# Attention's groups written out on every engine, and a GpSimd loop over eight tiles with copied indices in the experts' stage

## What was changed

Two parts. In attention, `every_period` calls all 16 groups one after the other on every engine; TensorE's program is as before. In the experts' stage, GpSimd's program becomes the loop over eight tiles that the other engines use (first and last eight tiles written out, seven turns between). For each gather and each scatter it first copies the tile's two indices of each partition (one for each half of 128 rows) into a small tile (`src` or `dst`), waits for that copy, and gives the indirect DMAs the small tile.

```diff
--- before.py
+++ after.py
@@ -631,13 +631,10 @@
 
         block = ctx.enter_context(nc.Block())
 
-        def every_period(eng, period):
-
-            period(0, 0, 0, "first")
-            with eng.Fori(0, GROUPS // 2 - 1) as i:
-                period(2 * i + 1, 1, i, "inner")
-                period(2 * i + 2, 0, i + 1, "inner")
-            period(GROUPS - 1, 1, GROUPS // 2 - 1, "last")
+        def every_period(period):
+
+            for g in range(GROUPS):
+                period(g, g % 2, g // 2, "first" if g == 0 else "last" if g == GROUPS - 1 else "inner")
 
         def items(s, where):
 
...
@@ -1297,7 +1293,11 @@
         pXT = ctx.enter_context(nc.psum_tensor("pXT", [P, 2, KC, TS], F16))
         pGU = [ctx.enter_context(nc.psum_tensor(f"pGU{u}", [P, 2, FC, TS], F32)) for u in range(2)]
         pY = ctx.enter_context(nc.psum_tensor("pY", [P, HALVES, D], F32))
+        src = [sb(f"src{r}", [P, HALVES], I32) for r in range(GI)]
+        dst = [sb(f"dst{r}", [P, HALVES], I32) for r in range(GI)]
         idx_loaded = sem("idx_loaded")
+        src_picked = sem("src_picked")
+        dst_picked = sem("dst_picked")
         gathered = [sem(f"gathered{r}") for r in range(XG)]
         scattered = [sem(f"scattered{r}") for r in range(YR)]
         passed = sem("passed")
@@ -1372,30 +1372,37 @@
 
         @block.gpsimd
         def _(pool):
-            def gather(n):
-                r = n % XG
-                if n >= XG:
+            def gather(n, r, k):
+                if not below(n, XG):
                     wait_alone(pool, xT_done, n - XG + 1, passed)
+                nc.gpsimd.tensor_copy(src[r][:, :], idx[:, bass.ds(n * HALVES, HALVES), 0]).then_inc(src_picked, 1)
+                wait_alone(pool, src_picked, n + 1, passed)
                 for h in range(HALVES):
                     nc.gpsimd.indirect_dma_start(xg[r][:, h, :], None, xn_d,
-                                                 bass.IndirectOffsetOnAxis(idx[:, HALVES * n + h, 0:1].bitcast(U32), 0),
+                                                 bass.IndirectOffsetOnAxis(src[r][:, h:h + 1].bitcast(U32), 0),
                                                  bounds_check=TOK - 1).then_inc(gathered[r], 16)
 
-            def scatter(n):
+            def scatter(n, r, k):
                 pool.wait_ge(y_copied, n + 1)
+                nc.gpsimd.tensor_copy(dst[r][:, :], idx[:, bass.ds(n * HALVES, HALVES), 1]).then_inc(dst_picked, 1)
+                wait_alone(pool, dst_picked, n + 1, passed)
                 for h in range(HALVES):
-                    nc.gpsimd.indirect_dma_start(y_d, bass.IndirectOffsetOnAxis(idx[:, HALVES * n + h, 1:2].bitcast(U32), 0),
-                                                 y[n % YR][:, h, :], None, bounds_check=2 * TOK - 1,
-                                                 oob_is_err=False).then_inc(scattered[n % YR], 16)
+                    nc.gpsimd.indirect_dma_start(y_d, bass.IndirectOffsetOnAxis(dst[r][:, h:h + 1].bitcast(U32), 0),
+                                                 y[r % YR][:, h, :], None, bounds_check=2 * TOK - 1,
+                                                 oob_is_err=False).then_inc(scattered[r % YR], 16)
+
+            def step(n, r, k):
+                if not last_ones(n, AHEAD):
+                    gather(n + AHEAD, (r + AHEAD) % GI, k + (r + AHEAD) // GI)
+                if not below(n, BEHIND):
+                    scatter(n - BEHIND, (r - BEHIND) % GI, k + (r - BEHIND) // GI)
 
             pool.wait_ge(idx_loaded, 16)
             for n in range(AHEAD):
-                gather(n)
-            for n in range(SLOT_TILES + BEHIND):
-                if n + AHEAD < SLOT_TILES:
-                    gather(n + AHEAD)
-                if n >= BEHIND:
-                    scatter(n - BEHIND)
+                gather(n, n, 0)
+            every_tile(pool, step)
+            for n in range(SLOT_TILES - BEHIND, SLOT_TILES):
+                scatter(n, n % GI, n // GI)
             for r in range(YR):
                 pool.wait_ge(scattered[r], 16 * HALVES * SLOT_TILES // YR)
```

More of the change, by code:

```diff
@@ L755, in period @@
                             store(g + rel, n)
-            every_period(sp, period)
+            every_period(period)
             for kind, n in after_last():
@@ L829, in _ @@
             pool.wait_ge(j_made, 1)
-            every_period(pool, period)
+            every_period(period)
             for q in range(SENDS):
@@ L891, in period @@
                             fold(g + rel, n, last_unit(g, rel, n, where))
-            every_period(dve, period)
+            every_period(period)
             number_tiles(dve)
@@ L936, in period @@
                             shift_copy(g + rel, n, *in_ring(g, kind, rel, n, where))
-            every_period(act, period)
+            every_period(period)
             for kind, n in after_last():
@@ L1046, in period @@
                             shift_transpose(g + rel, n, *in_ring(g, kind, rel, n, where))
-            for g in range(GROUPS):
-                period(g, g % 2, g // 2, "first" if g == 0 else "last" if g == GROUPS - 1 else "inner")
+            every_period(period)
             for s in range(NSTEP - LAG, NSTEP):
```

## The program it belongs to

```python
def layer(x, w_qkv, w_o, gate_w, gate_up_proj, down_proj):      # x: (4, 2048, 256)
    xn = layernorm(x)                                           # no weights
    # attention: 16 heads of 16, causal, scores / 16, float32
    q, k, v = per_head(xn @ w_qkv)
    attn = softmax(where(causal, q @ k.T / sqrt(256), -1e30)) @ v @ w_o
    # experts: 8, two for each token
    p = softmax(xn @ gate_w.T); w, e = top_k(p, 2); w = w / sum(w)
    gate, up = split(xn @ gate_up_proj[e])                      # 256 -> 2 x 256
    ffn = sum_over_two(w * ((silu(gate) * up) @ down_proj[e]))
    return x + attn + ffn
```

## Where the time went without the edit

| what | value |
|---|---|
| time, median of 3 runs | 2225.32 us (2217.92 to 2229.64) |
| profiled execution: time, span | 2224.43 us, 2222.7 us |
| PE busy | 1967.8 us (89%) |
| DVE busy | 1661.1 us (75%) |
| ACT busy | 1537.0 us (69%) |
| POOL busy | 835.6 us (38%) |
| 1720 to 2120 us: PE, DVE, ACT, POOL busy | 380.36, 150.44, 215.59, 289.07 us |

### One profiled run, no edit

How to read it: one execution, slowest core, us unless ns; L and a number is a source line. 1 busy time by engine, 2 the same in 40 slices (tenths; PEclk the granted TensorE clock), 3 DMA queues, 4 the chain that set the end, 5 groups by cost and what they waited for, 6 DMA issues and landing times. The chain is left out here.

```text
span 2222.7 us, 60190 instructions
## 1 busy us (share of the span) xinstructions
PE 1967.8 (89%) x20524; PEld 902.8 (41%) x20525; DVE 1661.1 (75%) x2067; ACT 1537.0 (69%) x3224; POOL 835.6 (38%) x1285
## 2 busy tenths in 40 slices
PE   5997489999999999999999999999999799999950
PEld 3664123333233233232333323323332488888840
DVE  6665999999899898789879989879995234434347
ACT  2443078888788888788878878878888555555520
POOL 4222023332323324133232332413333477777740
PEclk9999589999999999899989999989999899999985
DMA  5998222120330302303123030230300446555549
GB/s 171 312 310 262 55 48 33 39 64 7 62 60 12 64 12 57 64 7 64 21 48 62 10 64 12 57 64 7 64 7 10 115 132 178 164 165 171 157 145 351
DMA packets 136779, 205.86 MB, mean 93 GB/s; under 512 B 24165, under 2 KB 94318, under 8 KB 134512
## 3 DMA queue, kind: packets, MB, share of 16 engines
q1 hardware_dynamic: 110192, 158.69, 27.1%
q0 software_dynamic: 17920, 35.82, 5.5%
q10 hardware_dynamic: 8448, 8.39, 1.1%
HBM read 125.46 MB, written 78.92 MB: 92 GB/s over the span
## 5 line engine op out<-in xcount | busy, mean ns | idle before, releaser
L930 ACT ACTIVATE prob<-pS 128x512 f32<-128x512 f32 (+3 forms) x2560 | 1207.9, 533 | 222.4 <-PE pS L987 174.6
L863 DVE TENSOR_REDUCE part_max<-pM 128x2 f32<-128x1024 f32 (+1 forms) x1024 | 1162.9, 1187 | 139.0 <-PE pM L959 127.3
L1008 PE MATMUL pO<-prob,v_op 128*32 128x256 f32 (+1 forms) x9216 | 726.9, 388 | 25.5 <-ACT oT_sb L909 24.5
L987 PE MATMUL pS<-q_op,k_op 50*128 50x512 f16 (+3 forms) x2560 | 526.4, 362 | 42.2 <-ACT prob L930 40.7
L959 PE MATMUL pM<-k_op,q_op 48*128 48x512 f16 (+3 forms) x2560 | 492.6, 363 | 41.9 <-DVE part_max L863 28.2
L818 POOL TENSOR_SCALAR_AFFINE_SELECT prob<-prob 128x512 f32<-128x512 f32 x256 | 163.9, 640 | 625.0 <-ACT prob L930 624.2
L987 PEld LDWEIGHTS pS<-q_op,k_op 50*128 50x128 f16 x2560 | 143.8, 93 | 557.1 <-ACT prob L930 490.7
L1008 PEld LDWEIGHTS pO<-prob,v_op 128*32 128x32 f32 x9216 | 185.2, 109 | 348.0 <-issue 179.4
L1497 PE MATMUL pGU<-xgT,w_gu 128*128 128x256 f16 x1728 | 203.0, 275 | 2.6 <-ACT xgT L1408 2.4
L1497 PEld LDWEIGHTS pGU<-xgT,w_gu 128*128 x1728 | 169.3, 98 | 32.8 <-issue 4.5
L789 POOL DMA_INDIRECT slot_d<-token_now,slot_now x128 | 133.9, 1046 | 113.6 <-POOL token_now L787 53.7
(11 more groups left out here) (160 smaller groups left out, 1368.9 us busy)
## 6 DMA issues: line engine op xcount, KB each, us to landing
split_d<-parts SPq DMA_DIRECT2D x64, 256.0 KB, 5.0
v_d<-v_sb SPq DMA_DIRECT2D x16, 1024.0 KB, 5.0
v_op<-v_d SPq DMA_DIRECT2D x16, 1024.0 KB, 5.0
ys<-y_d SPq DMA_DIRECT2D x32, 512.0 KB, 11.0
q_op<-split_d SPq DMA_DIRECT2D x96, 128.0 KB
k_op<-split_d SPq DMA_DIRECT2D x96, 128.0 KB
x_sb<-in_L_attn_x SPq DMA_DIRECT2D x16, 512.0 KB, 6.3
stage<-in_L_ffn_gate_up_proj SPq DMA_DIRECT2D x32, 256.0 KB, 5.1
```

The lines of the kernel that those rows point to most:

```text
L863: nc.vector.tensor_reduce(part_max[c % 2][:, :, pairs[0], qt % QT, slot], pM[bank][:, :, 0:w], AX.X, ALU.max).then_inc(bank_read[bank], 1)
L930: nc.scalar.activation(prob[s % RING][:, h, w0:CH], pS[score_bank(GH * s + h)][:, w0:CH], ACT.Exp, scale=kappa).then_inc(exp_done, 1)
L987: nc.tensor.matmul(pS[score_bank(GH * s + h)][:, w0:CH], k_op[u][rows, i, kt * P:(kt + 1) * P], q_op[u][rows, i, c * CH + w0:(c + 1) * CH] ...
L1008: last = nc.tensor.matmul(pO[h * VW:(h + 1) * VW, w0:w1], v_op[u][:, kt, h, :], prob[s % RING][:, h, w0:w1], start=kt == 0 and x == 0, sto ...
```

## Timing with the edit

Slower: a run takes 4.2% more time than it did.

| | before | after |
|---|---|---|
| median time | 2224.56 us | 2319.26 us |
| range of the runs | 2217.92 to 2230.1 us | 2313.6 to 2323.2 us |
| span of the profiled execution | 2222.7 us | 2310.1 us |

The ratio is 1.0422, with a 95% interval of 1.0404 to 1.0439: the kernel became 94.7 us slower.

A forecast was written before the change was run, and what follows sets the result against it. The prediction took GpSimd to bound the experts' stage, and ScalarE and TensorE to pace each other in attention. It summed 2225 + 108 (copies) + 8 (loop) - 14 (attention) = 2327 us and predicted 2325 us, range 2275 to 2365 us.

The forecast's parts named there:

- That GpSimd bounds the experts' stage: Experts' stage: the other engines keep pace with GpSimd, so whatever is added to its tile of 5.3 to 5.5 us lengthens the stage.
- The price of a copy: Experts' stage, GpSimd: 0.19 + 0.86 us replace 0.30 us before each DMA pair, 1.5 us a tile, 108 us for 72 tiles.
- its strongest opposite: Experts' stage: copy and wait hide behind 0.30 us of issue, attention's gain alone stays, 2208 us; over 0.5% faster: chance 0.05.
- The loop on GpSimd: Experts' stage: seven loop turns at an estimated 3 us each, partly inside the existing wait, add 8 us.
- The gain in attention: Attention: written-out code removes ScalarE's six loop-end stops of 2.7 to 3.0 us, 16.6 us in all; 14 us come back.

## Review

### Why the prediction was right, and where its terms were off

The main cause of the slower kernel is that GpSimd sets the pace of the experts' stage and now waits, twice for each tile, for its own index copy. With the copies alone, in a GpSimd program written out as before, the kernel took 2347.3 us against 2225.4 us, 121.9 us more. Against that stands a gain of 32.4 us in attention, measured with attention's part of the change alone (2193.0 us). The two add up to 89.5 us; the whole change measured 94.7 us. The 5 us between them lie in neither stage (experts' stage 513.1 us with the whole change, 514.6 us with the copies alone; attention 1424.5 us and, alone, 1423.7 us), so they are put down to the spread between executions.

**That GpSimd bounds the experts' stage** was right, though its busy share over the kernel is 38% and TensorE's 89%. What told it was that GpSimd's idle time was nearly all issue between one indirect DMA and the next (78.5 us, and 7.3 us of waits for other engines), while ScalarE waited 50.8 us for scatters. After the change that wait of ScalarE is 240.6 us and TensorE waits 84.3 us for ScalarE: the same chain, now open to see. Between 1750 and 2100 us TensorE's granted clock averages 0.91 (0.98 before). That follows from TensorE's waiting and is not a cause: GpSimd's own durations and gaps account for the stage's 121.1 us.

**The price of a copy** was predicted from the same sequence in attention, a copy of 0.19 us and 0.86 us until the DMA, in place of 0.30 us of issue: 0.75 us a pair, 108 us in all. It was slightly low: the copies took 0.24 and 0.21 us on average and the gap was 0.92 to 0.93 us, which with 0.30 us taken off is 0.83 to 0.87 us a pair and 120 to 125 us for 144 pairs; measured were 121.9 us.

**What the 0.92 us is** the prediction left open, and its strongest opposite was that it is a matter of attention's mixed work. It is not; it is the wait for a copy that has only just been made. With each copy made one pair of DMAs earlier, by the same engine and in front of the same kind of DMA, the gap was 0.15 to 0.17 us and the kernel took 2240.8 us, 15.4 us above the kernel before instead of 121.9 us. A small operation of GpSimd that waits for the one before it in this kernel stands 0.17 us behind it (the split of the shifts on GpSimd, in the timeline of before), so completion and wait alone are not 0.92 us. The remaining 0.75 us would be preparation of the indirect DMA that otherwise runs beside the instruction before it and can't begin until the wait has passed. That is argued from the two gaps; no run took it apart.

**The loop on GpSimd** was put at 8 us, what would be left of seven turns of 3 us. It costs nothing that can be told from the spread: with the loop, and the copies made by VectorE several tiles ahead, the kernel took 2226.8 us against 2225.4 us, and GpSimd stood idle 96.0 us before its DMAs, 95.8 us without the loop. The timeline of after has four gaps of 1.22 to 1.59 us in place of 0.30 or 0.92 us, but the written-out program with copies has six of 1.11 to 1.45 us, so no loop is needed for them. Carrying ScalarE's stop at a turn over to another engine and another loop was the weak step.

**The gain in attention** was mis-sized: 14 us were predicted, from ScalarE's six stops of 2.7 to 3.0 us, 16.6 us in all; 32.4 us were measured. The engine was the right one. With ScalarE alone written out the kernel took 2195.4 us, 32.1 us less than before; with SyncE, GpSimd and VectorE written out and ScalarE in its loop it took 2231.6 us, 4.2 us more. What was left out is what a stop does to TensorE. ScalarE's 2.65 us stop near 1105 us leaves TensorE idle for 2.4 us, and then TensorE's granted clock is 0.50 (1.2 GHz) until about 1131 us (0.50 in each stretch of 5 us from 1110 to 1130 us); the kernel runs slower while that lasts. In the 30 us from 1100 us ScalarE got through 17.5 us of work, in the following 30 us through 26.1 us; the difference of 8.6 us is three times the stop. Each of the six turns is followed by such a stretch: in the 50 us around them the clock averages 0.90, 0.93, 0.80, 0.76, 0.90 and 0.83, which at levels of 1.00 and 0.50 makes about 88 us at the lower one.

That the lower clock costs time of its own, beside the stop, is seen where the same program of attention ran with the same stops and less of it. In the profiled execution of the kernel with the copies a pair ahead the stops were 16.7 us (16.6 us before), but the same six stretches of 50 us hold only about 57 us at the lower clock, and attention took 1444.8 us instead of 1454.9 us. (In the two other kernels that keep this attention it took 1459.8 and 1453.3 us, with about 88 and 72 us at the lower clock behind the stops.) These are the 50 us around one turn, first before, then there (engines PE, PEld, DVE, ACT, POOL, then the granted clock):

```profile
1100.00:1150.00 50.00, 46.45 (x443) 13.44 (x435) 36.12 (x33) 34.38 (x81) 16.47 (x30) 0.76 0.37 71
1100.00:1150.00 50.00, 45.38 (x507) 13.96 (x499) 41.34 (x39) 39.85 (x92) 16.70 (x30) 0.93 0.36 71
```

With stops of 2.65 and 2.85 us ScalarE got through 34.4 us of work at a mean clock of 0.76, and through 39.9 us at 0.93. How the 32 us divide between stops and clock stays open: 16.6 us of stops and about 15 us of lower clock is the simplest reading, but when ScalarE alone kept its loop there were 22.9 us of stops and about 71 us at the lower clock, and attention took 1455.0 us all the same. The prediction could have had the term from the page of before, whose row of the granted clock (40 slices of 56 us, in tenths) falls to 8 three times in the middle of attention:

```profile
PEclk9999589999999999899989999989999899999985
```

A rule of the Trainium skill, "Runtime: NRT & Kernel Launch", section "Instruction fetch mechanics", is that a taken branch whose target lies outside the instructions held on the engine has to fetch them before going on. The section puts what is held at 512 instructions. By that rule ScalarE's loop over two groups, 690 instructions in the trace between two turns (320 of them exponentials), stops at each turn, and GpSimd's loop over eight tiles, 106 instructions, need not. The traces agree with both halves (2.7 to 3.0 us at ScalarE's turns, 96.0 us against 95.8 us of idle time on GpSimd). They also show a transfer of instructions at the right time: in each of the six stops the instruction queue moved one packet of 8 KB, here between 1104.6 and 1107.3 us (packets, MB, share of 16 engines):

```profile
q14 instruction: 1, 0.01, 1.0%
```

For which engine it was, and that the stop is the wait for it, no view shows.

Taken together, the terms 108, 8 and -14 us were 122, 1 and -32 us. The errors partly cancel, and so the predicted 2325 us lies within 6 us of the measured 2319.26 us; that it came so close is in part luck, for the sum is better than its parts.

### What to carry to other kernels

On an engine that does nothing but issue indirect DMAs, the busy share says little: look at what stands between one DMA and the next. If all of it is issue and others wait for its transfers, what is added there lengthens the stage. A wait for something made just before costs more than the instruction itself (0.92 us against 0.2 us), and an instruction without such a wait fits in part into the issue time (31.8 us of copies made the stage 13.3 us longer); make such a thing one step earlier (122 us became 15 us here) or on another engine (1 us).

A stop of a few microseconds at a loop's turn is worth removing only on the engine that TensorE waits for. Its price is the stop and what TensorE's clock gives up afterwards, here 32 us for 16.6 us of stops.

### What the runs showed of the hardware that I had not expected

- An indirect DMA on GpSimd began 0.92 us after an index copy when it waited for that copy, 0.15 us after a copy that it did not wait for, and 0.30 us after another indirect DMA.
- A loop with register-computed addresses and waits ran on GpSimd at the pace of the written-out program: 96.0 us and 95.8 us of idle time before 288 indirect DMAs.
- At one turn of ScalarE's loop TensorE stood idle for 2.4 us and its granted clock then fell from 1.00 to 0.50 for 24 us; matmuls in 5 us went from 72 to 38. Behind all six turns there was such a stretch, of 7 to 24 us. The Trainium skill, "TensorE: Matmul & The Clock Gate", Part 1, says that a clock gate, set by how busy TensorE has been, passes one of two levels, 1.2 or 2.4 GHz; the rows of 5 us that lie wholly on one side of the change agree, with 1.00 and 0.50.
- In each of the six stops of ScalarE at a turn, 2.7 to 3.0 us long, the instruction queue moved one packet of 8 KB.
